# A floor stored as an extra column, row sums moved behind a subtraction, and token rows issued later, in an eight-core vision transformer layer

## What was changed

In the middle, `weight_sums()` moves behind `shifted(0)`, and POOL waits for the third normalization of all tiles before it clears the result. In the loads, SP waits for the second third of the projection weights, not the first, before it issues the token rows and all that follows. At the end, the last tile's floor is a column beside the deviation that the maximum reads; its inverse is taken of the largest element itself, the scale is computed after the quotients, the quotients are transposed unrounded, and one DVE operation rounds and evacuates both halves. PE multiplies tile 1 after the transposes of tile 2, and ACT evacuates the other operand's scale (`fsb`) ahead of tile 1's transposes.

```diff
+    dev = sb("dev", [P, TILES, D + 1])
+    dve.memset(dev[:, TILES - 1, D:], DEVIATION_FLOOR).then_inc(s_floor, 1)
...
-                + [("wo", 2), ("qt", 0), ("fs", 0), ("qt", 1), ("ff", 0), ("ff", 1), ("qt", 2), ("ff", 2)])
+                + [("wo", 2), ("qt", 0), ("fs", 0), ("qt", 1), ("ff", 0), ("qt", 2), ("ff", 1), ("ff", 2)])
-    HALVES = (("ot", BLOCKS - 1), ("qt", TILES - 1))
+    HALVES = (("ot", BLOCKS - 1),)
...
-            sp.wait_ge(s_wproj[0], 16)
+            sp.wait_ge(s_wproj[1], 16)
             sp.dma_start(tokr[:].rearrange("p a d -> p (a d)"), token_rows).then_inc(s_tokr, 16)
...
+            pool.wait_ge(s_hn, TILES)
             pool.memset(res[:], 0.0).then_inc(s_clear, 1)
...
             square_sum(2)
+            fsb_evac()
             qt_evac(1)
-            fsb_evac()
             deviation_and_mean(0)
-            qt_evac(2)
             deviation_and_mean(1)
...
             def largest(t):
+                used = D
+                if t == TILES - 1:
+                    dve.wait_ge(s_floor, 1)
+                    used = D + 1
+                scale_at[t] = mark(dve.tensor_reduce(zscale[0:r, t, 0:1], dev[0:r, t, 0:used], AX.X, ALU.max,
                                                      apply_absolute_value=True))
...
+            def last_inverse():
+                t, r = TILES - 1, ROWS[TILES - 1]
+                settle(scale_at[t])
+                scale_at[t] = mark(dve.reciprocal(zscale[0:r, t, 2:3], zscale[0:r, t, 0:1]))
+            def last_quotients():
+                t, r = TILES - 1, ROWS[TILES - 1]
+                settle(scale_at[t])
+                dve.tensor_scalar(zr[0:r, t, :], dev[0:r, t, 0:D], zscale[0:r, t, 2:3], INT8_MAX, ALU.mult,
+                                  ALU.mult).then_inc(s_zr, 1)
+            def last_quantum():
+                t, r = TILES - 1, ROWS[TILES - 1]
+                dve.tensor_scalar(zscale[0:r, t, 1:2], zscale[0:r, t, 0:1], 1.0 / INT8_MAX, None,
+                                  ALU.mult).then_inc(s_quantum, 1)
+            def last_rounded():
                 t = TILES - 1
-                dve.wait_ge(s_qt_mm, t + 2)
-                dve.tensor_scalar(qT[:, t, 1, 0:ROWS[t]], ps[:, bank_of["qt", t, 1], P:P + ROWS[t]], -ROUND, None,
-                                  ALU.add).then_inc(s_qt_half, 1)
+                dve.wait_ge(s_qt_mm, t + 1)
+                dve.tensor_scalar(qT[:, t, :, 0:ROWS[t]],
+                                  ps[:, bank_of["qt", t, 0], 0:DC * P].rearrange("p (c n) -> p c n", c=DC)
+                                  [:, :, 0:ROWS[t]], ROUND, -ROUND, ALU.add, ALU.add).then_inc(s_qt_last, 1)
...
             norm3(2)
-            weight_sums()
             row_max(0)
             shifted(0)
+            weight_sums()
             row_max(1)
...
             deviation(2)
             largest(2)
             row_mean_of(2)
-            quantum(2)
-            inverse(2)
-            quantise(2)
+            last_inverse()
+            last_quotients()
+            last_quantum()
             feed_forward(0)
+            last_rounded()
             feed_forward(1)
-            last_turned_half()
             feed_forward(2)
             finish(2)
```

More of the change, by code:

```diff
@@ L140, in build_program @@
     row_mean = sb("row_mean", [P, TILES])
-    dev = sb("dev", [P, TILES, D])
+    dev = sb("dev", [P, TILES, D + 1])
     squares = sb("squares", [P, D])
@@ L172, in build_program @@
     s_root = {n: sem(f"s_root{n}") for n in (2, 3)}
+    s_floor = sem("s_floor")
     s_quantum, s_row_scale, s_devm = sem("s_quantum"), sem("s_row_scale"), sem("s_devm")
-    s_qt_half = sem("s_qt_half")
+    s_qt_last = sem("s_qt_last")
     s_fs_mm, s_fsb = sem("s_fs_mm"), sem("s_fsb")
@@ L455, in qt_evac @@
                     act.wait_ge(s_clear, 6)
[L456 to L459, removed]
                 act.activation(qT[:, t, :, 0:ROWS[t]],
@@ L502, in square_sum @@
                     act.wait_ge(s_var[4], t)
-                act.activation(squares[0:r, :], dev[0:r, t, :], ACT.Square,
+                act.activation(squares[0:r, :], dev[0:r, t, 0:D], ACT.Square,
                                accum_out=sumsq[0:r, t:t + 1]).then_inc(s_var[4], 1)
@@ L510, in deviation_and_mean @@
                 act.wait_ge(s_dev, t + 1)
-                act.activation(devm[0:r, t, :], dev[0:r, t, :], ACT.Identity,
+                act.activation(devm[0:r, t, :], dev[0:r, t, 0:D], ACT.Identity,
                                bias=row_mean[0:r, t:t + 1]).then_inc(s_devm, 1)
@@ L578, in drained @@
                     pe.wait_ge(s_mean, i + 1)
-                elif kind == "qt" and part == 1:
-                    pe.wait_ge(s_qt_half, 1)
+                elif kind == "qt" and i == TILES - 1:
+                    pe.wait_ge(s_qt_last, 1)
                 elif kind == "qt":
@@ L775, in qt @@
             def qt(t):
+                k_bank = bank("qt", t, 0)
+                pe.wait_ge(s_zr, t + 1)
                 for c in range(DC):
[L777 to L780, removed]
                     mm = pe.transpose(ps[:, k_bank, c * P:c * P + ROWS[t]], zr[0:ROWS[t], t, c * P:(c + 1) * P],
                                       ident[0:ROWS[t], 0:ROWS[t]])
-                    if c == 1 or ("qt", t) in HALVES:
-                        mm.then_inc(s_qt_mm, 1)
+                mm.then_inc(s_qt_mm, 1)
             def ff(t):
                 k_bank = bank("ff", t, 0)
-                pe.wait_ge(s_qt, t + 1)
+                if t == TILES - 1:
+                    pe.wait_ge(s_qt_last, 1)
+                else:
+                    pe.wait_ge(s_qt, t + 1)
                 if t == 0:
@@ L791, in ff @@
                 for c in range(DC):
-                    if c == 1 and ("qt", t) in HALVES:
-                        pe.wait_ge(s_qt_half, 1)
                     mm = pe.matmul(ps[0:ROWS[t], k_bank, 0:D], qT[:, t, c, 0:ROWS[t]], fq[:, c, :],
@@ L969, in deviation @@
                 dve.wait_ge(s_hb, t + 1)
-                dve.tensor_tensor(dev[0:r, t, :], ps[0:r, bank_of["wo", t, 0], 0:D], hb[0:r, t, :],
+                dve.tensor_tensor(dev[0:r, t, 0:D], ps[0:r, bank_of["wo", t, 0], 0:D], hb[0:r, t, :],
                                   ALU.add).then_inc(s_dev, 1)
@@ L975, in largest @@
                 dve.wait_ge(s_dev, t + 1)
-                scale_at[t] = mark(dve.tensor_reduce(zscale[0:r, t, 0:1], dev[0:r, t, :], AX.X, ALU.max,
+                used = D
+                if t == TILES - 1:
+                    dve.wait_ge(s_floor, 1)
+                    used = D + 1
+                scale_at[t] = mark(dve.tensor_reduce(zscale[0:r, t, 0:1], dev[0:r, t, 0:used], AX.X, ALU.max,
                                                      apply_absolute_value=True))
@@ L993, in quantise @@
                 settle(scale_at[t])
-                dve.tensor_scalar(zr[0:r, t, :], dev[0:r, t, :], zscale[0:r, t, 2:3], ROUND, ALU.mult,
+                dve.tensor_scalar(zr[0:r, t, :], dev[0:r, t, 0:D], zscale[0:r, t, 2:3], ROUND, ALU.mult,
                                   ALU.add).then_inc(s_zr, 1)
-            def last_turned_half():
+            def last_inverse():
[12 more added lines that the diff above has]
+            def last_rounded():
                 t = TILES - 1
-                dve.wait_ge(s_qt_mm, t + 2)
-                dve.tensor_scalar(qT[:, t, 1, 0:ROWS[t]], ps[:, bank_of["qt", t, 1], P:P + ROWS[t]], -ROUND, None,
-                                  ALU.add).then_inc(s_qt_half, 1)
+                dve.wait_ge(s_qt_mm, t + 1)
+                dve.tensor_scalar(qT[:, t, :, 0:ROWS[t]],
+                                  ps[:, bank_of["qt", t, 0], 0:DC * P].rearrange("p (c n) -> p c n", c=DC)
+                                  [:, :, 0:ROWS[t]], ROUND, -ROUND, ALU.add, ALU.add).then_inc(s_qt_last, 1)
             def feed_forward(t):
@@ L1016, in finish @@
                 dve.wait_ge(s_mean, t + 1)
-                dve.scalar_tensor_tensor(res[0:r, t, :], fo[0:r, t, :], row_mean[0:r, t:t + 1], dev[0:r, t, :],
+                dve.scalar_tensor_tensor(res[0:r, t, :], fo[0:r, t, :], row_mean[0:r, t:t + 1], dev[0:r, t, 0:D],
                                          ALU.add, ALU.add).then_inc(s_last, 1)
```

## What the kernel has to compute

```python
def _L0_ffn_ref(lhs, rhs):
    def _absmax_scale(x, axes):
        amax = jnp.max(jnp.abs(x), axis=axes, keepdims=True)
        return jnp.maximum(amax, 1e-12) / INT8_MAX
    lhs_scale = _absmax_scale(lhs, (2,))
    rhs_scale = _absmax_scale(rhs, (0,))
    q_lhs = jnp.clip(jnp.round(lhs / lhs_scale), -INT8_MAX, INT8_MAX).astype(jnp.int8)
    q_rhs = jnp.clip(jnp.round(rhs / rhs_scale), -INT8_MAX, INT8_MAX).astype(jnp.int8)
    acc = jax.lax.dot_general(q_lhs, q_rhs, (((2,), (0,)), ((), ())), preferred_element_type=jnp.int32)
    return acc.astype(jnp.float32) * lhs_scale * rhs_scale

h = _L0_tok_ref(x, ...)                              # tokens, 64 x 37 x 256
h = h + _L0_attn_ref(_layernorm(h, axis=-1), ...)
h = h + _L0_ffn_ref(_layernorm(h, axis=-1), L0_ffn_rhs)
```

## The kernel as it stood

| | before |
|---|---|
| median of 3 runs | 56.35 us (56.32 to 56.57) |
| the profiled execution: its time | 56.69 us |
| its span, slowest core (core 2) | 55.1 us (all cores: 54.2 to 55.1) |
| PE busy | 46.5 us, 84% of the span |
| DVE busy | 32.0 us, 58% |
| POOL busy | 31.4 us, 57% |
| ACT busy | 25.0 us, 45% |
| chain that ended last | PE 60%, DMA 14%, DVE 8%, issue 6%, ACT 2% |

### Its profile

How to read it: one execution, slowest core, us unless ns; L and a number is a source line. 1 busy time by engine, 2 the same in 40 slices (tenths; PEclk the granted TensorE clock), 3 DMA queues, 4 the chain that set the end, 5 groups by cost and what they waited for, 6 DMA issues and landing times.

```text
span 55.1 us, 1760 instructions; the slowest of 8 cores (54.2 to 55.1 us)
## 1 busy us (share of the span) xinstructions
PE 46.5 (84%) x550; PEld 36.8 (67%) x550; DVE 32.0 (58%) x96; ACT 25.0 (45%) x70; POOL 31.4 (57%) x62
## 2 busy tenths in 40 slices
PE   0999983699999999999796999999999999976300
PEld 0999840476856775988595799798899694833100
DVE  1006470179679947777892593393854189779420
ACT  0440000035010004298949979267479964697100
POOL 3990009894845270432669877888887015267800
PEclk9999999999999999999999999999999999999995
DMA  0399689999950000000000000000000000000052
GB/s 0 66 309 138 132 247 279 235 339 406 240 192 0 6 12 0 0 0 0 0 0 6 12 6 0 12 0 0 0 12 0 0 0 0 0 6 12 0 150 76
DMA packets 2059, 3.99 MB, mean 72 GB/s; under 512 B 241, under 2 KB 914, under 8 KB 2050
## 3 DMA queue, kind: packets, MB, share of 16 engines
q1 hardware_dynamic: 1904, 3.78, 25.0%
q10 hardware_dynamic: 146, 0.10, 0.7%
HBM read 3.56 MB, written 0.31 MB: 70 GB/s over the span
## 4 chain that ended last, share of the span: by engine, by line
PE 60%; DMA 14%; DVE 8%; issue 6%; ACT 2%; SPq 2%; POOL 1%; DVEq 0%; ACTq 0%; POOLq 0%
DMA wraw<-w_proj 14%; PE ps L619 12%; PE ps L732 6%; PE ps L747 6%; PE ps L771 6%; PE ps L699 6%; PE ps L688 5%; PE ps L654 3%; PE ps L636 3%; PE ps L720 2%; PE ps L760 2%; PE ps L713 2%; DVE st L862 2%; PE ps L794 2%; SPq L239 2%
## 5 line engine op out<-in xcount | busy, mean ns | idle before, releaser
L619 PE MATMUL ps<-wraw,xg 128*111 128x256 f32 (+1 forms) x36 | 9.1, 388 | 1.6 <-DMA wraw<-w_proj 1.6
L619 PEld LDWEIGHTS ps<-wraw,xg 128*111 128x111 f32 (+1 forms) x36 | 5.7, 172 | 4.1 <-issue 3.1
L326 POOL TENSOR_TENSOR rstd<-above,powers 111x1 f32<-111x1 f32 (+1 forms) x9 | 5.1, 568 | 5.1 <-DVE above L877 4.6
L408 ACT ACTIVATE musig_t<-ps 3x111 f32<-3x111 f32 (+1 forms) x3 | 0.7, 247 | 14.9 <-PE ps L645 14.9
L688 PE MATMUL ps<-hT,wa 128*128 128x111 f32 (+1 forms) x48 | 6.2, 277 | 0.1
L627 PE MATMUL ps<-ones 128*128 128x128 f32 x22 | 5.1, 405 | 1.4 <-POOL ones L347 1.4
L688 PEld LDWEIGHTS ps<-hT,wa 128*128 128x128 f32 x48 | 5.7, 191 | 0.6 <-issue 0.6
L314 POOL TENSOR_TENSOR musig<-above,powers 111x2 f32<-111x2 f32 (+1 forms) x3 | 2.3, 759 | 6.4 <-DVE eps L887 6.4
L627 PEld LDWEIGHTS ps<-ones 128*128 128x128 f32 x22 | 4.6, 305 | 1.6 <-issue 1.6
L424 ACT ACTIVATE KK<-ps,bkm,consts_sb 128x111 f32<-128x111 f32 (+1 forms) x12 | 4.2, 433 | 1.8 <-PE ps L688 1.8
L927 DVE TENSOR_REDUCE mx<-ps 101x16 f32<-101x592 f32 x4 | 3.1, 771 | 2.3 <-PE ps L720 2.2
(11 more groups left out here) (106 smaller groups left out, 94.1 us busy)
## 6 DMA issues: line engine op xcount, KB each, us to landing
wraw<-w_proj SPq DMA_DIRECT2D x3, 256.0 KB, 5.6
wa<-w_attn SPq DMA_DIRECT2D x1, 768.0 KB, 8.3
xc<-x_cols SPq DMA_DIRECT2D x2, 333.0 KB, 7.4
tokr<-token_rows SPq DMA_DIRECT2D x1, 336.0 KB, 6.4
wa<-w_attn SPq DMA_DIRECT2D x1, 256.0 KB, 9.0
ft<-ffn_t SPq DMA_DIRECT2D x1, 256.0 KB, 8.6
out<-res SPq DMA_DIRECT2D x2, 112.0 KB, 1.9
xc<-x_cols SPq DMA_DIRECT2D x1, 222.0 KB, 3.2
```

Of the source, the lines that this page charges most:

```text
L326: ins = pool.tensor_tensor(rstd[n][0:r, t:t + 1], above[n][0:r, t:t + 1], powers[0:r, 1:2], ALU.pow)
L619: mm = pe.matmul(ps[0:PROJ_COLS[t], bank_of["proj", t, 0], 0:D], xg[t][:, k, :], wraw[:, k, :], start=(k == 0), stop=(t == 0 and k == KC - 1))
```

## A guess before measuring

The kernel was taken as a relay ending late on TensorE, its chain of waits 60% PE. Gains of 0.37 + 0.40 + 0.15 + 0.15 = 1.07 us took 56.35 to 55.3 us, 54.8 to 55.9 in 8 of 10 cases.

## Measured

Change in run time: +2.1%.

The changed kernel took 58.32 us as the median of four runs (57.62 to 58.98), the kernel before 56.46 us beside it. In the two longest executions (58.97 and 58.98) single cores spanned up to 57.4 us, and the ratio to the kernel before, 1.0209 with an interval of 1.015 to 1.0269, leaves them out and rests on the other two: slower by 1.2 us. The profiled execution took 57.62 us, its slowest core (core 2 again) spanned 56.0 us (all cores: 54.2 to 56.0; before 54.2 to 55.1).

A forecast was written before the change was run, and what follows sets the result against it.

The forecast's parts named there:

- The loads: Token rows issued about 2 us later compete less with the projection weights' last third, for which PE idles 1.30 us: 0.15 us.
- rival: Late token rows make GpSimd's position sum hold back the first normalizations by over 1 us: 56.7 us; slower by over 0.5%: 0.06.
- The normalization of tile 2 without the clear beside it: Middle: without GpSimd's clear beside it, 0.40 us instead of 0.77; tile 2's transposes start on its end, 0.37 us gained.
- The row sums behind the subtraction: Middle: 0.67 us row sums moved back, nearly closing PE's 0.44 us gap ahead of block 1's scores: 0.40 us.
- The two steps of the middle: Normalization without the clear, 0.37 us, and row sums moved back, 0.40 us.
- the way from there to the tail: From 30 us to the tail PE is in the chain nearly without gaps, so the middle's gain should be handed through.
- The tail: Scale's step off the chain, 0.26 us, less for one-engine evacuation and the middle tile's product behind the transposes: 0.15 us kept.

## Afterwards

### Why the prediction was wrong

The forecast was 55.3 us, a gain of 1.07 us; the kernel lost 1.2 us. Two costs stand behind this, one of which had no term in the forecast, and most of the expected gain was not there to be had.

The main cause was not in the forecast at all, which put it at nothing without a reason: the memset that fills the floor's column is one more instruction at the head of VectorE's list. In this list the 60th and the 188th recorded instruction start 0.43 to 0.48 us after the one ahead, on all eight cores of all eight kernels measured. Before the change both are waits behind long running instructions, and the delay is hidden. One place further, it falls on a moments step (0.36 us idle) and on the last deviation (0.25 us idle). With the whole change kept and only this memset moved to GpSimd, the ratio to before went from 1.0209 to 1.0019. With the loads put back, the same move took it from 1.0079 to 0.9948. A memset of one column, read by nothing, added at the head of the list of the kernel before made it 0.97% slower, and put behind the 60th instruction 0.38% slower, with only the second idle time. The delay moves the block scores 0.4 us later and lengthens the stretch from first to last deviation by 0.33 us, from 4.10 to 4.43.

The loads: the forecast gave 0.15 us of gain for less competition with the projection weights, and named as its rival that the token rows come late and hold back GpSimd's position sum. On the slowest core the rival's mechanism came true. The last third of the weights did arrive earlier there (PE idle 0.23 instead of 1.30 us). But the position sum started at 13.94 instead of 12.30 us, the patch deviations wait behind it in GpSimd's list, and PE waited 0.55 us for them. The rows' lateness is not the whole mechanism: with only the later loads put into the kernel before, GpSimd waited about 1.5 us for the rows on two cores, while on five one of its small instructions on the constants took 0.91 to 1.01 us instead of 0.29 to 0.32, beside VectorE's multiplication of tile 1's columns, which now land 1.1 us earlier. This second cost is 0.83% when put into the kernel before alone, and putting the loads back in the changed kernel takes the ratio from 1.0209 to 1.0079. The failed step is "issued later, so less competition": it priced what the weights gain, left the rows' own deadline to the rival, and did not ask what the earlier columns would run beside.

The normalization of tile 2 without the clear beside it: forecast 0.40 us instead of 0.77, measured 0.41. The term "0.37 us off the chain" failed in its size: the transposes start at once behind block 0's scores on PE, so they come only 0.22 us earlier, counted from the start of those scores (0.69 instead of 0.91 us). The rest was slack. The Trainium skill (SBUF — State Buffer, "SBUF: two separate sides") says that VectorE in a two-port mode and GpSimd lock a shared port pair against each other for a whole instruction. This trace agrees that the later of the two is held up: the normalization took 0.77 us when it started 0.16 us behind the clear and 0.41 us without it, and the clear 0.74 us either way. The 0.36 us of delay are less than the 0.58 us that the clear still ran.

The row sums behind the subtraction: forecast 0.40 us, by closing a gap of 0.44 us on PE ahead of block 1's scores. The gap is still 0.39 us: this step took the gap for a wait for the subtraction, and nearly all of it is PE's own waiting list. PE stands in six waits in a row ahead of block 1's scores; in the trace they start 0.106 us apart, and from the first of them to the scores it takes 0.64 us in both kernels. The first one starts 0.04 us behind the subtraction's end. But counted from the start of block 0's scores, PE's last product ahead of the waits started at 2.87 us before the change and the subtraction ended at 2.91: the subtraction held PE up by at most 0.05 us. After the change the two stand at 2.61 and 2.60. The row maximum, which cannot start before block 0's scores end, now starts 0.18 us behind them. The two steps of the middle together brought 0.32 us (3.59 to 3.27 from block 0's scores to block 1's) where 0.77 was forecast. By these times nearly all of it is PE's own earlier work on tile 2; no run has either step alone, so this split is an estimate from the trace. What the forecast said of the way from there to the tail, that a gain is handed through, was right: the stretch between is 13.9 to 14.0 us in all kernels.

The tail: the scale off the chain, one evacuation in place of two halves, forecast 0.15 us; from the last deviation to the end it measured 0.09 us (4.66 to 4.57). The mechanism was right (the quotients start 1.39 us behind the last deviation instead of 1.58) and the size too large by 0.06 us; the 0.33 us of delay ahead of it swallowed it.

With the loads put back and the memset on GpSimd, what is left gains 0.5% (ratio 0.9948, interval 0.9913 to 0.9982), which fits 0.32 + 0.09 = 0.41 us. Not settled is why the two costs together, about 2.6 points above this kernel, are larger than the costs added singly to the kernel before (0.97 and 0.83): the intervals, each about half a point wide or more, leave room for either.

### What to carry to other kernels

An added instruction can cost more by where it shifts the rest of its engine's list than by its own time: after an edit, look for new idle times that nothing releases, at the same instruction in all cores, and try the edit on another engine's list. A delayed load should be priced by the deadline of its first reader and of everything in order behind that reader, not only by what it clears the way for; and a load that lands earlier moves its reader, perhaps beside another engine's work that it holds up. When a step on the chain gets shorter, look up what PE is doing at the new time before booking the whole difference. An idle time ahead of a product can be the price of the waits themselves, and then it does not close when what they wait for comes earlier.

### What the runs showed of the hardware

In VectorE's list a delay of 0.43 to 0.48 us stands at recorded instruction 60 and at 188, 128 apart, and none at 124 where that could be seen (0.04 us after the one ahead). In the DMA records of the traces the first 8 KB transfer of the instruction queue within the span starts 0.6 to 1.0 us after VectorE's 60th instruction on 61 of the 64 cores traced, whether that instruction came at 16.3 or at 17.9 us, and 1.1 to 1.9 us after it on the other three; another starts 0.55 to 0.94 us after the 188th on all of them. On core 2, the first:

```
                                         no. 60 starts    8 KB transfer
before                                   17.29            18.23
after                                    17.85            18.52
after, loads put back                    16.82            17.50
after, loads put back, floor on GpSimd   16.88            17.55
```

So the delay probably marks a boundary in the loading of instructions. The transfers start after the delayed instruction, and on the three cores with a later transfer the delay was the same; that the refill itself causes it was not isolated and is argued from this timing. The Trainium skill (Runtime: NRT & Kernel Launch, "Instruction fetch mechanics") has refills in blocks of 256 instructions, with a cost at the boundary that is mostly hidden. Here the places are 128 recorded instructions apart, and the cost is hidden only where a running instruction covers it: 0.35 to 0.37 us and 0.25 to 0.26 us of idle time where none does.

VectorE's multiplication of tile 1's columns (two inputs in SBUF, 128x666) held up GpSimd's small instructions on the constants, which read SBUF as well. Of 13 of them that started while the multiplication ran, in all traces together, 12 took 0.91 to 1.01 us; the 243 others took at most 0.32 us. GpSimd's memset of 128x2048, which only writes, took 1.81 us with the multiplication beside it and without. These are coincidences in the traces; no run isolates them.
